# Last outputs by quarters, an earlier row preload, and a re-shared last norm in a fused attention and slot kernel

**Trace summary.** The page is one execution under the profiler, slowest core; times in us unless marked ns, Lnnn a source line. Parts: engine busy times, 40 slices in busy tenths (PEclk is TensorE's granted clock), DMA queues, the critical chain, the costliest instruction groups (busy, mean ns, idle before and its releaser), DMA issues.

```text
span 684.9 us, 15844 instructions
## 1 busy us (share of the span) xinstructions
PE 669.8 (98%) x4622; PEld 540.6 (79%) x4622; DVE 600.7 (88%) x1988; ACT 514.1 (75%) x1479; POOL 389.9 (57%) x831
## 2 busy tenths in 40 slices
PE   8999999999999999999999999999999999999896
PEld 5867878787787977878797887879788787978774
DVE  6688988798989898998989899898989989889975
ACT  4979889878596887959697795959779595876451
POOL 4727877363756658375665837566583756655310
PEclk9999999999999999999999999999999999999999
DMA  8343020204232140424224042422404142121004
GB/s 231 117 154 79 15 64 1 63 2 139 47 123 64 60 126 3 138 48 124 62 64 123 1 136 51 124 62 67 121 1 143 44 124 63 63 62 63 1 29 157
DMA packets 49115, 54.11 MB, mean 79 GB/s; under 512 B 6212, under 2 KB 40582, under 8 KB 49030
## 3 DMA queue, kind: packets, MB, share of 16 engines
q1 hardware_dynamic: 48260, 52.57, 27.8%
q10 hardware_dynamic: 770, 0.53, 0.3%
HBM read 20.58 MB, written 16.78 MB: 55 GB/s over the span
## 4 chain that ended last, share of the span: by engine, by line
PE 90%; DVE 4%; POOL 2%; DMA 1%; issue 1%; ACT 1%; SPq 0%; DVEq 0%; POOLq 0%; ACTq 0%
PE ps L322 18%; PE ps L352 17%; PE ps L446 15%; PE ps L479 7%; PE ps L418 6%; PE ps L549 6%; PE ps L534 4%; PE ps L644 4%; PE ps L491 2%; PE ps L395 2%; PE ps L401 2%; PE ps L620 2%; PE ps L398 2%; PE ps L309 1%; DMA X<-in_W_scT 1%
## 5 line engine op out<-in xcount | busy, mean ns | idle before, releaser
L242 POOL TENSOR_TENSOR Z<-Z,QB 128x512 f32<-128x512 f32 x60 | 77.5, 1291 | 78.8 <-ACT Z L851 77.0
L796 ACT ACTIVATE xn<-X,rs 128x255 f32<-128x255 f32 x126 | 65.5, 602 | 70.5 <-POOL rs L1565 70.5
L446 PE MATMUL ps<-Vh,Eh 128*128 128x256 f32 x320 | 88.8, 305 | 1.1 <-ACT Eh L872 0.8
L352 PE MATMUL ps<-W1h,xh 128*128 128x354 f32 x256 | 88.6, 346 | 0.0
L352 PE MATMUL ps<-W1h,xl 128*128 128x354 f32 x256 | 83.0, 324 | 0.6 <-DVE xl L1056 0.6
L352 PE MATMUL ps<-W1l,xh 128*128 128x354 f32 x256 | 83.1, 325 | 0.0
L446 PE MATMUL ps<-Vl,Eh 128*128 128x256 f32 x320 | 80.8, 280 | 0.0
L1063 DVE TENSOR_TENSOR Vl<-ps,Vh 128x256 fp32r<-128x256 f32 x128 | 53.8, 420 | 24.9 <-ACT Vh L821 22.5
L1120 DVE TENSOR_TENSOR El<-ps,Eh 128x128 fp32r<-128x128 f32 (+3 forms) x128 | 61.6, 483 | 12.4 <-ACT Eh L872 11.1
L269 POOL TENSOR_SCALAR xm<-X,rs 128x256 f32<-128x256 f32 x124 | 68.9, 569 | 1.4 <-POOL rs L1574 1.4
L862 ACT ACTIVATE E<-ps,nmax 128x128 f32<-128x128 f32 (+3 forms) x128 | 68.2, 540 | 2.0 <-DVE nmax L1112 1.6
(11 more groups left out here) (247 smaller groups left out, 1959.1 us busy)
## 6 DMA issues: line engine op xcount, KB each, us to landing
X<-in_x SPq DMA_DIRECT2D x32, 512.0 KB, 4.5
xmT<-Z SPq DMA_DIRECT2D x120, 128.0 KB, 2.3
out_x<-X SPq DMA_DIRECT2D x30, 512.0 KB, 3.6
out_x<-X SPq DMA_DIRECT2D x4, 256.0 KB, 2.5
X<-in_gru_whhT SPq DMA_DIRECT2D x1, 768.0 KB
wih<-in_gru_wihT SPq DMA_DIRECT2D x1, 768.0 KB, 6.4
X<-in_W_v ACTq DMA_DIRECT2D x1, 256.0 KB, 5.0
X<-in_W_outT ACTq DMA_DIRECT2D x1, 256.0 KB, 6.5
```

The source lines that it names most:

```text
L242: e.tensor_tensor(Z[:, i + 1, :], Z[:, i, :], QB[:, :], ALU.mult).then_inc(s["zm"], 1)
L352: ins = e.matmul(p[:, 0:FEATS], x[:, d, c, t * 128:t * 128 + 128], w[:, c, :], start=j == 0, stop=j == 5)
L446: ins = e.matmul(p[:, 0:D], w[:, r % 2, j * 128:j * 128 + 128], v[:, (2 * k + d) % 4, j, :], start=z == 0, stop=z == len(parts) - 1)
L796: ins = e.activation(xn[:, d, t, 0:D - 1], X[:, b % NX, t, 0:D - 1], ACT.Identity, bias=rs[:, d, 2, t:t + 1], scale=rs[:, d, 1, t:t + 1])
```

**Starting point.**

| What | Value |
|---|---|
| median of 3 runs | 687.0 us (686.99 to 687.36) |
| the profiled execution's own time | 686.67 us |
| its span | 684.9 us |
| TensorE (PE) busy | 669.8 us, 98% |
| VectorE (DVE) busy | 600.7 us, 88% |
| ScalarE (ACT) busy | 514.1 us, 75% |
| GpSimd (POOL) busy | 389.9 us, 57% |
| PE busy, stretch 0 to 15 us | 12.59 of 15.00 us |
| PE busy, stretch 30 to 60 us | 28.24 of 30.00 us |
| PE busy, stretch 552 to 594 us | 41.99 of 42.00 us |
| PE busy, stretch 640 to 661 us | 19.70 of 21.00 us |
| PE busy, stretch 661 to 685 us | 18.17 of 24.00 us |
| mean granted clock, 661 to 685 us | 0.99 of full speed |

**Reference program.**

```python
x = x + attn(layernorm(x))
#   q = tanh(xn @ W_charge.T + b_charge);  phi_c = mags * q ** arange(5)
#   shell = xn @ W_shell.T + b_shell;      shell = shell / |shell|
#   proj = shell @ omega.T + rff_bias;     phi_s = concat(cos(proj), sin(proj)) * scale
#   phi = outer(phi_c, phi_s).reshape(..., 320) @ W_combine.T
#   attn = softmax(causal(phi @ phi.T * T / temp));  out = (attn @ V) @ W_out.T + b_out
x = x + ffn(layernorm(x))
#   h = gelu(concat(x, slot_mean) @ w1.T + b1);  route = (h @ w2.T + b2) / (|tau| + 0.1)
#   alpha = softmax over the top 8 of 64 slots
#   slot_input = alpha.T @ x, divided by the sum of alpha;  GRU step on the slots (r, z, n)
#   out = (alpha @ (S_new @ wv.T + bv)) @ wo.T + bo
```

**Modification.** Seven edits, beside new orders of the hand-written stages:

1. The last pair's first output half is produced, added and stored as four quarters (128 tokens of one sequence each), each in a PSUM bank of its own and with a signal of its own.
2. `residual()` moves from behind `out_mm(14, 1)` to ahead of `gather(15)`, and `warm(12)` becomes `warm(4)`.
3. The gates n and z of the last pair go to two PSUM banks with a signal each; `al_t(15)` moves behind `out_mm(14, 1)`.
4. Pair 14 is stored in halves (2 token blocks of a sequence) and not by whole sequences; the last half of the last sequence is stored from ScalarE's queue.
5. The second norm of the last pair: VectorE now makes all four blocks of the first sequence and blocks 0 and 1 of the second, GpSimd blocks 2 and 3 of the second. Before, GpSimd made the first sequence and VectorE the second.
6. The shell weights' column is subtracted on ScalarE in two instructions (negate the column, then add it) and not on GpSimd in one.
7. One more `keep_warm(1)` ahead of `weights_setup(0)`.

```diff
@@ norms, all engines @@
-        def lm_norm_ops(e, k, d):
+        def lm_norm_ops(e, k, d, blocks=range(4), signal="lm_n"):
...
-            for t in range(4):
+            for t in blocks:
...
-            ins.then_inc(s["lm_n"], 1)
+            ins.then_inc(s[signal], 1)
@@ TensorE @@
             def end_gx_nz():
                 k = NP - 1
-                p, before = G.take(s["gz"], 1)
-                at["nz", k] = p
...
-                for j in range(4):
-                    ins = gate(k, p, j * 128, (4, 5, 2, 3)[j])
-                ins.then_inc(s["gx_mm"], 1)
+                for z in range(2):
+                    p, before = T.take(s["gz"], 1) if z else G.take(s["gn"], k + 1)
+                    at["zg" if z else "nz", k] = p
...
+                    for j in range(2):
+                        ins = gate(k, p, j * 128, (2 if z else 4) + j)
+                    ins.then_inc(s["gx_z" if z else "gx_mm"], 1)
@@ out_mm @@
+                if k == NP - 1 and u == 0:
+                    e.wait_ge(s["aT"], k + 1)
+                    e.wait_ge(s["sv"], k + 1)
+                    for t in range(2):
+                        for d in range(2):
+                            p, before = (T if t else G).take(s["finq"], 2 * t + d + 1)
...
+                            at["quarter", t, d] = p
+                            e.matmul(p[:, 0:D], aT[own(d), t * 128:t * 128 + 128], SV[own(d), :],
+                                     start=True, stop=True).then_inc(s["of_q"], 1)
+                    return
@@ TensorE's order, first and last lines @@
-            first_warm(); weights_setup(0); weights_setup(1); xn_t(0, 0, 0); xn_t(0, 0, 1); keep_warm(1)
+            first_warm(); keep_warm(1); weights_setup(0); weights_setup(1); xn_t(0, 0, 0); xn_t(0, 0, 1)
...
-            gather(14); out_mm(13, 0); gi_t(14); gx_rz(14); xm_t(15, 0, 0); xm_t(15, 0, 1); gx_n(14)
-            xm_t(15, 1, 0); xm_t(15, 1, 1); hidden(15, 0); hidden(15, 1); end_route(0); al_t(14); end_route(1)
-            end_rt_t(0); out_mm(13, 1); end_rt_t(1); warm(12); slot_v(14); gather(15); out_mm(14, 0); gi_t(15)
-            al_t(15); end_gx_r(); end_gx_nz(); out_mm(14, 1); residual(); slot_v(15); out_mm(15, 0)
-            out_mm(15, 1)
+            gather(14); out_mm(13, 0); gi_t(14); gx_rz(14); xm_t(15, 0, 0); xm_t(15, 0, 1); xm_t(15, 1, 0)
+            gx_n(14); xm_t(15, 1, 1); hidden(15, 0); hidden(15, 1); end_route(0); al_t(14); end_route(1)
+            end_rt_t(0); out_mm(13, 1); end_rt_t(1); warm(4); slot_v(14); residual(); gather(15)
+            out_mm(14, 0); gi_t(15); end_gx_r(); end_gx_nz(); out_mm(14, 1); al_t(15); slot_v(15)
+            out_mm(15, 0); out_mm(15, 1)
@@ ScalarE @@
+            def shell_setup():
+                e.wait_ge(s["wsh"], 16 * 2)
+                e.activation(negated_s, wsc[:, D - 1:D], ACT.Copy, scale=-1.0).then_inc(s["wsh_neg"], 1)
+                e.wait_ge(s["wsh_neg"], 1)
+                e.activation(wsc[:, 0:D - 1], wsc[:, 0:D - 1], ACT.Identity, bias=negated_s,
+                             scale=1.0).then_inc(s["wsh_shift"], 1)
...
+            def last_store():
+                e.wait_ge(s["fia"], 1)
+                e.dma_start(out[B - 1].rearrange("(t p) d -> p t d", p=128)[:, 2:4, :],
+                            X[:, (B - 1) % NX, 2:4, :]).then_inc(s[f"st{(B - 1) % NX}"], 16)
@@ VectorE @@
+            def last_quarter(t, d):
+                b = 2 * (NP - 1) + d
+                e.wait_ge(s["lm_n"], b + 1)
+                e.wait_ge(s["of_q"], 2 * t + d + 1)
+                xv = X[:, b % NX, t, :]
+                e.tensor_tensor(xv, at["quarter", t, d][:, 0:D], xv, ALU.add).then_inc(s["finq"], 1)
...
+            def end_norm_a_setup():
+                e.wait_ge(s["lm_n"], B - 2)
+                lm_norm_ops(e, NP - 1, 0)
+
             def end_norm_b_setup():
-                e.wait_ge(s["lm_n"], B - 1)
-                lm_norm_ops(e, NP - 1, 1)
+                lm_norm_ops(e, NP - 1, 1, range(0, 2))
@@ VectorE's order, opening and end @@
-            clear_setup(); ln_stats(0, 0, 0); ln_stats(0, 0, 1); scale_a_setup(); biases_setup()
-            ln_stats(0, 1, 0); ln_stats(0, 1, 1); norm_setup(); weights_high(); scale_b_setup()
-            weights_low(0); weights_low(1); ln_stats(1, 0, 0); xn_low(0, 0, 0); xn_low(0, 0, 1)
+            clear_setup(); ln_stats(0, 0, 0); ln_stats(0, 0, 1); scale_a_setup(); ln_stats(0, 1, 0)
+            biases_setup(); ln_stats(0, 1, 1); norm_setup(); scale_b_setup(); weights_high()
+            ln_stats(1, 0, 0); weights_low(0); xn_low(0, 0, 0); weights_low(1); xn_low(0, 0, 1)
...
-            attended(15, 7); gathered(14); lm_stats(15, 7); finish(13, 0, 0); end_scale_b_setup()
-            finish(13, 0, 1); gates(14); end_norm_b_setup(); xm_low(15, 0, 0); xm_low(15, 0, 1)
...
+            attended(15, 6); lm_stats(15, 5); lm_stats(15, 6); attended(15, 7); gathered(14); lm_stats(15, 7)
+            end_scale_b_setup(); finish(13, 0, 0); end_norm_a_setup(); end_norm_b_setup(); gates(14)
...
-            end_candidate(); end_slots_setup(); finish(14, 1, 0); finish(14, 1, 1); slot_values(15)
-            finish(15, 0, 0); finish(15, 0, 1); last_copy()
+            end_slots_setup(); finish(14, 1, 0); slot_values(15); finish(14, 1, 1); last_quarter(0, 0)
+            last_quarter(0, 1); last_quarter(1, 0); last_quarter(1, 1); last_copy()
@@ GpSimd @@
-            def shell_setup():
-                e.wait_ge(s["wsh"], 16 * 2)
-                e.tensor_scalar(wsc[:, 0:D - 1], wsc[:, 0:D - 1], wsc[:, D - 1:D], None,
-                                ALU.subtract).then_inc(s["wsh_shift"], 1)
...
-                if k == NP - 1 and d:
+                if k == NP - 1:
+                    if d:
+                        lm_norm_ops(e, k, d, range(2, 4), "lm_half")
                     return
@@ SyncE, store @@
+                if k == NP - 1 and d == 0:
+                    for t in range(2):
+                        for z in range(2):
+                            e.wait_ge(s["finq"], 2 * t + z + 1)
+                            e.dma_start(out[2 * k + z].rearrange("(t p) d -> p t d", p=128)[:, t, :],
+                                        X[:, (2 * k + z) % NX, t, :]).then_inc(s[f"st{(2 * k + z) % NX}"], 16)
+                    return
                 if k == NP - 1:
+                    e.wait_ge(s["fin"], 4 * k + 1)
+                    e.dma_start(out[2 * k].rearrange("(t p) d -> p t d", p=128)[:, 2:4, :],
+                                X[:, (2 * k) % NX, 2:4, :]).then_inc(s[f"st{(2 * k) % NX}"], 16)
+                    return
+                if k == NP - 2:
```

More of the change, by code:

```diff
@@ L718, in _ @@
[L718 to L737, removed]
@@ new lines, in _ @@
+            keep_warm(1); proj(0, 0, 0); proj(0, 0, 1); xn_t(0, 1, 0); xn_t(0, 1, 1); proj(0, 0, 2)
+            proj(0, 0, 3); proj(0, 1, 0); proj(0, 1, 1); proj(0, 1, 2); xn_t(1, 0, 0); xn_t(1, 0, 1)
+            proj(0, 1, 3); slot_setup(); gates_setup(); states_setup(0); states_setup(1); states_setup(2)
+            q_t(0); xn_t(1, 1, 0); states_setup(3); states_setup(4); proj(1, 0, 0); proj(1, 0, 1)
+            proj(1, 0, 2); z_t(0); xn_t(1, 1, 1); states_setup(5); phi(0); proj(1, 0, 3); proj(1, 1, 0)
@@ new lines, in _ @@
+            logits(0, 0); proj(1, 1, 1); proj(1, 1, 2); e_t(0, 0); proj(1, 1, 3); e_t(0, 1); logits(0, 1)
+            e_t(0, 2); values(0, 0); values(0, 1); e_t(0, 3); e_t(0, 4); logits(0, 2); q_t(1); values(0, 2)
+            e_t(0, 5); values(0, 3); values(0, 4); z_t(1); xn_t(2, 0, 0); xn_t(2, 0, 1); e_t(0, 6)
+            values(0, 5); proj(2, 0, 0); values(0, 6); xn_t(2, 1, 0); proj(2, 0, 1); xn_t(2, 1, 1); phi(1)
+            e_t(0, 7); proj(2, 0, 2); proj(2, 0, 3); logits(1, 0); xn_t(3, 0, 0); proj(2, 1, 0); values(0, 7)
@@ new lines, in _ @@
+            xn_t(3, 0, 1); e_t(1, 0); proj(2, 1, 1); e_t(1, 1); proj(2, 1, 2); logits(1, 1); e_t(1, 2)
+            values(1, 0); xm_t(0, 0, 0); proj(2, 1, 3); e_t(1, 3); values(1, 1); e_t(1, 4); values(1, 2)
+            xm_t(0, 0, 1); logits(1, 2); q_t(2); xm_t(0, 1, 0); values(1, 3); e_t(1, 5); hidden(0, 0)
+            xm_t(0, 1, 1); values(1, 4); z_t(2); hidden(0, 1); xn_t(3, 1, 0); e_t(1, 6); values(1, 5)
+            route(0); xn_t(3, 1, 1); values(1, 6); proj(3, 0, 0); rt_t(0); proj(3, 0, 1); phi(2); e_t(1, 7)
@@ new lines, in _ @@
+            proj(3, 0, 2); proj(3, 0, 3); logits(2, 0); xn_t(4, 0, 0); values(1, 7); e_t(2, 0); proj(3, 1, 0)
+            proj(3, 1, 1); xm_t(1, 0, 0); values(2, 0); proj(3, 1, 2); xm_t(1, 0, 1); e_t(2, 1); proj(3, 1, 3)
+            logits(2, 1); gather(0); e_t(2, 2); values(2, 1); hidden(1, 0); q_t(3); gi_t(0); values(2, 2)
+            gx_rz(0); e_t(2, 3); e_t(2, 4); xm_t(1, 1, 0); values(2, 3); xm_t(1, 1, 1); logits(2, 2); gx_n(0)
+            hidden(1, 1); xn_t(4, 0, 1); z_t(3); e_t(2, 5); values(2, 4); route(1); al_t(0); values(2, 5)
@@ new lines, in _ @@
```

(106 more changed lines are left out.)

254 lines of the change are left out of this document (92 added, 162 removed).

**After the run.** New time over old: 0.9986, so close to no change.

The changed kernel takes 685.86 us (median of 22 runs, 683.9 to 688.32) against 686.95 us before (median of 22 runs, 686.08 to 688.18). The ratio is 0.9986, 95% interval 0.9980 to 0.9992: 1.1 us or 0.14% faster. Its runs spread over 4.4 us, those of before over 2.1 us. Each kernel was profiled in one execution only, and executions of one kernel differ by more than a microsecond, so a small difference between two traces can be chance.

The account below looks back on a forecast made before the run. TensorE, busy 98% of the span, was taken as the bound, with the middle loop unedited. Opening 0.3, last norm 0.6, gates and preload 0.9 and stores 0.2 sum to 2.0 us off, hence 685.0 us, range 683.0 to 687.0.

Parts of the forecast that it names:

- The opening: First stages: the shell's column moves from GpSimd to idle ScalarE and GpSimd is freed for the first norm; 0.3 us off.
- the way to the other side: Opening and last stages: new orders open a TensorE wait of some 3 us, time 688.0 us; chance of slower 0.09.
- The last norm: Last pair's second norm, shared anew: second batch almost 2 us sooner, only TensorE's 0.59 us wait goes; 0.6 us off.
- The candidate's gates and the preload: Tail: split n and z signals start the candidate's sum 0.4 us sooner, moved preload saves about 0.5 us; 0.9 us.
- The stores and quarters: Tail: with early quarters and one store issued by ScalarE, the last issue ends about 0.2 us sooner.

**Why the time fell in the range though the opening went the other way.**

The kernel became 1.1 us faster, 2.0 us was forecast; the outcome that came, within 0.2%, had been given a chance of 0.28 and a larger gain 0.63. The main cause of the gain is the end of the program, from the last three pairs on: with the new opening taken out again and the new end kept, the kernel took 685.25 us, 1.7 us less than before (ratio 0.9973, 0.9962 to 0.9984), and with the new opening alone it gained nothing (687.34 against 686.98 us). The largest part of it is that the last slot product follows the gather of the last pair sooner, after 9.93 us and not after 10.74 us. The new opening took 0.6 us back by the medians (the intervals of 0.9973 and of the changed kernel's 0.9986, 0.9980 to 0.9992, just overlap).

- **The opening, forecast 0.3 us faster: the step that failed.** The forecast priced the shell's column, 0.94 us on GpSimd against some 0.7 us on ScalarE, and let the reordering of the first stages be free. The column itself was sized well (0.74 us measured, and the first transposes of the normed rows start 0.8 us sooner with the old orders). But with only the orders of the first three pairs put back the kernel took 684.12 us (five runs, ratio 0.9965, 0.9951 to 0.9978) against 685.86 us, two intervals that do not touch, so the orders cost more than the column brings.
- **What of the new orders costs the time stays open.** The prediction named a wait of TensorE opened by the new orders as the way to the other side, at some 3 us. Such waits are in the traces: VectorE meets statistics of a sequence whose load has not landed and stands 0.96 us in the changed kernel and 1.70 us in the kernel before with the new opening, and TensorE waits 0.53 to 0.92 us for copies and low halves behind them. The Trainium skill says in "PSUM — Partial Sum Buffer", section "Engine vs sequencer instructions", that the queues of ScalarE, VectorE and GpSimd are strictly first in, first out; these traces agree with it. That these waits are the loss is not shown. The changed kernel starts its first charge transposes, 20 us on, at 31.68 us, and with the old opening put back they start at 31.72 us. Moving the biases' copies back alone took one wait away and gave 685.60 us, moving the heads of VectorE's and ScalarE's queues back gave 685.68 us, both within the spread of the changed kernel. The later functions of the first three pairs were not tried by themselves. In the one profiled execution of each, the changed kernel is 0.7 us longer than with the old opening, and it holds a wait of 0.8 us, near the end, for the copies of pair 15's powers; this wait comes and goes with either opening.
- **The last norm, forecast 0.6 us.** Put back with the few functions around it, it made TensorE's stretch between the gathers of pairs 14 and 15 0.74 us longer; the kernel was 0.4 us slower by the medians (686.25 against 685.86 us), with intervals that overlap. The mechanism holds: the second sequence's rows are ready some 2 us sooner, as forecast (at 651.90 us and not at 653.57 us). But it was forecast as a gain on the kernel before, and against that this stretch is no shorter (20.62 against 20.58 us), with waits of 0.31 and 0.22 us in place of 0.59 us. The share only keeps what the new orders bring: with the old norm the gather of pair 14 still starts sooner than before (644.78 against 645.15 us), and TensorE then waits twice for the rows, 0.64 and 0.59 us.
- **The candidate's gates and the preload, forecast 0.9 us.** From the gather of pair 15 to the last slot product it was 10.74 us in both kernels with the old end and is 9.91 to 9.93 us in all six with the new one, 0.8 us less. By the distance from the copy of the gathered input, 0.41 us is the split of the gates (3.55 to 3.14 us up to the candidate's sum) and the rest of 0.79 us, 0.38 us, the preload taken out of the way; 0.4 and 0.5 us were forecast. This division is read from traces; no run took one of the two out by itself.
- **The stores and quarters, forecast 0.2 us.** From the last slot product to the end of the span it was 8.4 us and is 8.3 us. The last issue ended 5.56 us after the product (682.03 - 676.47) and now ends 5.33 us after it (680.52 - 675.19), as forecast, but what follows the last issue takes some 0.1 us longer. The quarters and the stores were not tried by themselves.
- **Not priced: the new orders of the last stages.** With them a 1.15 us wait of TensorE behind the routing logits of pair 14 is 0.23 us. With the old opening the way from the gather of pair 12 to that of pair 14 falls from 68.03 to 66.85 us; in the changed kernel it is 67.73 us, since its trace has the wait of 0.8 us for the powers there. With the old norm in place only 0.25 us reaches the gather of pair 15 (88.61 us from the gather of pair 12 before, 88.36 us with the norm put back).

The two profiled executions, of before and after, add up as follows: 0.1 us less up to the first charge transposes, 0.1 us up to the gather of pair 12, 0.3 us from there to the gather of pair 15, 0.8 us to the last slot product and 0.1 us behind it, 1.4 us of span in all, of which the medians show 1.1 us. So of the forecast 2.0 us the 0.9 us of gates and preload came nearly whole and 0.1 of the 0.2 us of the stores. Where the norm's 0.6 us were forecast there are 0.3 us, mixed with the unpriced orders, and the opening, forecast at 0.3 us, is a loss by the medians. That the time lay in the range is in part luck: the range did not reckon with a gain and a loss by the new orders, and these had opposite signs.

**What to carry to other kernels.**

Price a reordering as one would an instruction, and try it by itself: "the same functions" is not "the same time", and here the orders of the first three pairs alone cost 1.7 us by the medians of 22 and 5 runs. A wait that shows in a trace is not yet the loss: one wait of 0.85 us was taken away, the first transposes behind it started 0.6 us sooner, and the next joint of the queues came no sooner. So take a gain or a loss at the start for what is left of it at the first point where everything joins: here 0.8 us had become 0.2 us after 20 us. And before explaining a difference of one microsecond from two traces, check that the profiled executions differ as the medians do.

**What the runs showed of the hardware.**

- The time at which equal transfers land sets a wait or not: the copies of pair 15's powers, issued over the same 5.22 us, made TensorE wait 0.8 us in one profiled execution and not at all in another. With the new orders of the last stages this wait shows in three of six profiled executions, each of another kernel (0.8, 0.7 and 0.3 us), with the old ones in none of two.
- The granted clock in the opening is not set by the opening's instructions alone. Before, and with the old opening put back, a stretch between 11 and 15 us ran in part at the 1.2 GHz level (granted clock 0.64 and 0.63 over these 4 us); the changed kernel shows 1.00 there, and the kernel with the same opening and the old norm at the end shows 0.66. The Trainium skill says in "TensorE: Matmul & The Clock Gate", section "What's actually happening", that the number of products run at the lower clock differs from run to run of one kernel. No kernel here was profiled twice; the two kernels with the same opening, at 1.00 and 0.66, fit it. In the changed kernel the full clock there brought no time: the first charge transposes start at 31.68 us, and at 31.72 us with the old opening put back, which has the lower clock but fewer waits of TensorE for VectorE.
